# Retention stage: the turned heads copied by ScalarE, the last score unit copied by ScalarE and masked in place by GpSimd

## The chip, the cores and the metric

One core of a Trainium2 chip runs the whole program. The metric is the device time of one execution in microseconds (us), as the median of several runs; lower is better.

## The reference

The program is a small transformer forward pass over an input of 8 batches x 256 tokens x 256 features. It has ten stages in a row; the one that is changed is the retention of the second layer. Cut to what matters:

```python
q, k, v = jnp.split(x @ w_qkv, 3, axis=-1)          # then _xpos on q and k, 16 heads of 16 features
scores = jnp.einsum('bhtd,bhsd->bhts', q, k) * D ** (-0.5)
scores = scores * mask[None]                        # gamma ** (t - s) where t >= s, otherwise 0
y = jnp.einsum('bhts,bhsd->bhtd', scores, v)
yn = (yg - mu) / jnp.sqrt(var + EPS)                # per head; then * gn_weight + gn_bias
out = jax.nn.silu(x @ w_g) * yn
return out @ w_proj
```

## The kernel before

The stages run one after another, each as a pipeline over the 8 batches. Every engine has its own instruction list, written out by hand in the kernel, and the engines meet only at semaphores. In each stage a function `step(b, ...)` per engine gives the order of its instructions for batch `b`; batches before and after `b` appear in the same step, which is how the pipeline is staggered. An instruction that waits holds up everything behind it on its own engine.

In retention (`retain()` on each engine) the decay factor has already been folded into q and k, so that the mask left over is only causal: 1 where t >= s, otherwise 0, a 128 x 128 triangle called `causal`. One batch has 256 tokens, that is two tiles of 128, and 16 heads, taken four at a time: four score units, `q` = 0 to 3. Of the four 128 x 128 tiles of a head's transposed scores one is zero and is left out. So a unit has three PSUM banks of 128 x 512 (four heads each): tile (0,0), which needs the triangle; tile (0,1), which lies wholly in the past and needs none; tile (1,1), which needs the triangle. Even units use banks 0 to 2 and the first half of `probs`, odd units banks 3 to 5 and the second half.

The path of a unit:

- TensorE, `scores_T(b, p, q)` (L711): 12 matmuls, `rs_done` after each bank.
- VectorE, `mask(b, q, j)` (L1403): multiplies bank (j, j) by `causal` into `probs`; two per unit, `masked` after each.
- ScalarE, `past(b, q)` (L971): copies the middle bank into `probs`, `copied`.
- TensorE, `weigh(b, p, q)` (L600, in `values`): 16 matmuls of `probs` with the values, `pv_done`.
- ScalarE, `keep_heads(b, p, q, 1)` (L920): copies the sum out of bank 6.

When a batch has its four units, TensorE turns the heads with `turn_heads` (L585, four transposes for each token tile j, `o_turned`), VectorE copies each turned tile into `yc` with its own `keep_heads` (L1409, `heads_kept`), ScalarE squares it (L976), VectorE sums the squares and adds the epsilon (`variance`, L1414 and L1416), ScalarE takes the root (L980), and VectorE refines the reciprocal in five small steps of `refine` (L1424, L1427, L1430, L1433, L1438), which lie between the masks of units 0 and 1 two batches later. The last, L1438, sets `group_rstd_ready`. GpSimd then runs `gating` (L1692, L1694, L1696, L1698: four operations on 128 x 512 in a row), and sets `gated`.

TensorE's order around the last unit of a batch matters here: `weigh(b, p, 2)`, then `scores_T(b+1, p, 0)`, then `weigh(b, p, 3)`, then `scores_T(b+1, p, 1)`, the first turn of batch b, and so on. GpSimd's step is `augment(b+1)` (L1670, the copy of the next values), then `gating(b-2)`. The next stage, `output`, starts with copies of the gated rows (L1342).

Of the kernel before, what the change touches and what calls it, by code (L numbers as in the profile page):

```python
# [19 lines left out]
P = 128  # L20
NB, T, D = 8, 256, 256
H, HD = 16, 16
# [88 lines left out]
def macaron_kernel(nc, a, out, schedule=SCHEDULE):  # L111
    ctx = ExitStack()
    with ctx:
# [3 lines left out]
        def sem(name):  # L117
            return ctx.enter_context(nc.semaphore(name))
# [120 lines left out]
        def bank(i, *shape):  # L239
# [28 lines left out]
            sem(n) for n in ("s_done", "max_done", "m_step", "m_ready", "m_turned", "mT_ready", "st_done", "exp_done"))  # L268
        vaug_ready, pv_done, o_kept, o_turned, recip_done, normed = (
            sem(n) for n in ("vaug_ready", "pv_done", "o_kept", "o_turned", "recip_done", "normed"))  # L270
        rs_done, masked, copied, variance_step, heads_kept, squared, rooted, root_step, group_rstd_ready, gate_step, gated = (
            sem(n) for n in ("rs_done", "masked", "copied", "variance_step", "heads_kept", "squared",
                             "rooted", "root_step", "group_rstd_ready", "gate_step", "gated"))
# [159 lines left out]
        def _(pe):  # L433
# [268 lines left out]
            def retain():  # L702
                def scores_T(b, p, q):

                    for i, (kj, tj) in enumerate(((0, 0), (0, 1), (1, 1))):
                        if i == 0:
                            wait(pe, masked, b * 8 + (2 * q - 2))
                            wait(pe, copied, b * 4 + (q - 1))
                        for g in range(4):
                            rows, pair = slice(64 * (q // 2), 64 * (q // 2) + 64), 4 * (q % 2) + g  # L710
                            m = nc.tensor.matmul(bank(3 * (q % 2) + i, 4, P)[:, g, :],  # L711
                                                 stack[rows, b, pair, 1, kj * P:(kj + 1) * P],
                                                 stack[rows, b, pair, 0, tj * P:(tj + 1) * P], start=True, stop=True)
                        m.then_inc(rs_done, 1)

                def weigh(b, p, q):
                    pe.wait_ge(masked, b * 8 + (2 * q + 2))
                    pe.wait_ge(copied, b * 4 + (q + 1))
                    values(b, p, q, 1)

                pe.wait_ge(multiplied, 2 * NB * 3)
                pe.wait_ge(vg_kept, 3 * NB)

                def step(b, p):
                    if present(b):
                        stack_landed(pe, 1, b)
                        scores_T(b, p, 0)
                    if preceding(b):
                        weigh(b - 1, 1 - p, 3)
                    if not present(b):  # L730
                        turn_out(0, 0, 1)
                    if present(b):
                        scores_T(b, p, 1)
                    if preceding(b):
                        turn_heads(b - 1, 1 - p, 1, (0,))
                    if present(b):
                        weigh(b, p, 0)
                        scores_T(b, p, 2)
                    if preceding(b):
                        turn_heads(b - 1, 1 - p, 1, (1,))  # L740
                    if present(b):
                        weigh(b, p, 1)
                        scores_T(b, p, 3)
                        weigh(b, p, 2)
                unrolled(step)
# [70 lines left out]
        def _(act):  # L816
# [149 lines left out]
            def retain():  # L966
                def past(b, q):

                    act.wait_ge(rs_done, b * 12 + (3 * q + 2))
                    act.wait_ge(pv_done, b * QUADS + (NB * QUADS + q - 1))  # L970
                    nc.scalar.activation(probs[:, q % 2, 0, :, P:T], bank(3 * (q % 2) + 1, 4, P), ACT.Copy).then_inc(copied, 1)  # L971

                def square(b, p, j):

                    act.wait_ge(heads_kept, b * 2 + (j + 1) + START)
                    nc.scalar.activation(ysq[:, j], yc[:, p, j], ACT.Square).then_inc(squared, 1)  # L976

                def root_of_variance(b):
                    act.wait_ge(variance_step, b * 3 + 3)
                    nc.scalar.activation(groot, gve, ACT.Sqrt).then_inc(rooted, 1)  # L980

                def step(b, p, h):
                    if present(b):
                        past(b, 0)
                    if preceding(b):
                        keep_heads(b - 1, 1 - p, 3, 1)
                    if present(b):
                        past(b, 1)
                        keep_heads(b, p, 0, 1)
                    if present(b):  # L990
                        past(b, 2)
                    if preceding(b):
                        square(b - 1, 1 - p, 0)
                    if present(b):
                        keep_heads(b, p, 1, 1)
                        past(b, 3)
                    if not present(b):
                        first_keep_out(1)
                    if preceding(b):
                        square(b - 1, 1 - p, 1)  # L1000
                    if present(b):
                        keep_heads(b, p, 2, 1)
                    if preceding(b):
                        root_of_variance(b - 1)


                nc.scalar.activation(sc(29), ident[:, 0:1], ACT.Sqrt)
                act.wait_ge(low_done, 2 * NB)
                pipeline(act, step)
# [68 lines left out]
        def _(dve):  # L1078
# [318 lines left out]
            def retain():  # L1397
# [5 lines left out]
                    V.tensor_tensor(probs[:, q % 2, j, :, 0:P], bank(3 * (q % 2) + 2 * j, 4, P),  # L1403
                                    causal.unsqueeze(1).to_broadcast([P, 4, P]), ALU.mult).then_inc(masked, 1)

                def keep_heads(b, p, j):

                    dve.wait_ge(o_turned, b * 2 + (2 * NB + j + 1) + START)
                    V.tensor_copy(yc[:, p, j], bank(7, H, 32)[:, :, 0:HD]).then_inc(heads_kept, 1)  # L1409

                def variance(b):
                    for j in range(TT):
                        dve.wait_ge(squared, b * 2 + (j + 1))
# [26 lines left out]
                def step(b, p, h):  # L1440
                    two_back = not isinstance(b, int) or b >= 2
                    if isinstance(b, int) and b == NB:
                        first_fetches(1)
                    for i in range(4):
                        if present(b):
                            mask(b, i // 2, i % 2)
                        if two_back:
                            refine(b - 2, p, i)
                    if two_back:
                        refine(b - 2, p, 4)  # L1450
                    if preceding(b) and present(b - 1):
                        keep_heads(b - 1, 1 - p, 0)
                    if present(b):
                        mask(b, 2, 0)
                        mask(b, 2, 1)
                    if preceding(b) and present(b - 1):
                        keep_heads(b - 1, 1 - p, 1)
                    if present(b):
                        mask(b, 3, 0)
                        mask(b, 3, 1)  # L1460
                    if preceding(b) and present(b - 1):
                        variance(b - 1)
                dve.wait_ge(in_causal, 16)
# [127 lines left out]
        def _(pool):  # L1591
# [89 lines left out]
            def retain():  # L1681
                def gating(b, p):

                    y = yc[:, p].rearrange("p j h d -> p j (h d)")
                    yh = yc[:, p].rearrange("p j h d -> p (j h) d")
                    rstd_all = grstd[:, p].rearrange("p j h -> p (j h)").unsqueeze(2).to_broadcast([P, TT * H, HD])

                    def for_both(w):
                        return w.unsqueeze(1).to_broadcast([P, TT, D])

                    pool.wait_ge(group_rstd_ready, b + 1)
                    G.tensor_tensor(yh, yh, rstd_all, ALU.mult).then_inc(gate_step, 1)  # L1692
                    pool.wait_ge(gate_step, b * 3 + 1)
                    G.tensor_tensor(y, y, for_both(gnw), ALU.mult).then_inc(gate_step, 1)  # L1694
                    pool.wait_ge(gate_step, b * 3 + 2)
                    G.tensor_tensor(y, y, for_both(gnb), ALU.add).then_inc(gate_step, 1)  # L1696
                    wait_apart(pool, gate_step, b * 3 + 3)
                    G.tensor_tensor(vout[:, tiles(b), :], y, silug[:, tiles(b), :], ALU.mult).then_inc(gated, 1)  # L1698

                augment(0, 0, 1)  # L1700
                def step(b, p, h):
                    if following(b) and present(b):
                        augment(b + 1, 1 - p, 1)
                    if isinstance(b, int) and b == 1:
                        pool.wait_ge(in_gn, 32)
                    if not isinstance(b, int) or b >= 2:
                        gating(b - 2, p)
                pipeline_by_two(pool, step, lead=2, end=NB + 2)

            def gate(r):  # L1710
# [80 lines left out]
```

## Time and profile before

| | |
|---|---|
| median of 3 runs | 693.2 us (693.2, 693.45, 687.03) |
| the profiled execution | 694.54 us, its span 692.7 us |
| retention stage in the span | about 530 to 607 us |
| mean granted TensorE clock | 0.934 of full speed |

The span is the part that the profiler sees; the execution around it adds about 2 us. Times in the rows below count from the start of the span. The granted clock of TensorE is 1.00 at 2.4 GHz and 0.50 at 1.2 GHz.

### The profile page before, as it was taken

What the parts mean: (1) busy time and instruction counts of PE and PEld (TensorE: products, weight loads), DVE (VectorE), ACT (ScalarE), POOL (GpSimd) and SP (SyncE); (2) the same over time, 40 slices, a digit from 0 to 9 for tenths busy, and PEclk for the clock granted to TensorE, in tenths of its full rate; (3) what the DMA queues carried; (4) which work ended last, traced back from release to release, by engine and by line L of the source; (5) the groups of instructions that cost most, each with busy time, mean ns of one, the idle gap of its engine ahead of it and who ended that gap; (6) DMA issues with size and microseconds to landing.
All of it is one profiled execution on the core that took longest, in us unless ns stands there. A gap on an engine that the chain in (4) does not pass through costs nothing.

```text
span 692.7 us, 13018 instructions
## 1 busy us (share of the span) xinstructions
PE 555.3 (80%) x4500; PEld 398.0 (57%) x4500; DVE 496.2 (72%) x1120; ACT 329.6 (48%) x548; POOL 239.2 (35%) x210
## 2 busy tenths in 40 slices
PE   2689867886888888787599898978996999878883
PEld 1478746663444444465478765567884666566551
DVE  4988557887767776327668589967763579966995
ACT  4567802321766566732667724432334346522542
POOL 1233104566000000000223037625664065662772
PEclk9899989997899999999989999989997589999997
DMA  8500001545000000002200001112446000010223
GB/s 294 175 0 0 1 0 33 140 133 159 25 1 2 1 1 2 1 23 67 92 1 0 0 4 43 45 32 61 123 137 166 2 2 2 2 37 1 70 75 99
DMA packets 41840, 35.58 MB, mean 51 GB/s; under 512 B 3392, under 2 KB 38592, under 8 KB 41792
## 3 DMA queue, kind: packets, MB, share of 16 engines
q1 hardware_dynamic: 40256, 30.75, 14.8%
q0 software_dynamic: 1536, 4.20, 2.1%
q8 instruction: 30, 0.49, 0.3%
q14 instruction: 18, 0.15, 0.1%
HBM read 16.06 MB, written 2.10 MB: 26 GB/s over the span
## 4 chain that ended last, share of the span: by engine, by line
PE 32%; DVE 32%; issue 18%; POOL 8%; ACT 7%; DVEq 1%; DMA 1%; SPq 0%; POOLq 0%; ACTq 0%
DVE turned_x L1214 7%; PE ps L600 6%; DVE mx L1301 6%; PE ps L470 3%; POOL ropes L1651 3%; PE ps L513 3%; PE ps L761 3%; DVE found L1500 3%; PE ps L585 3%; POOL rstd L1597 3%; PE ps L711 2%; PE ps L534 2%; PE ps L440 2%; PE ps L485 2%; DVE top L1492 2%
## 5 line engine op out<-in xcount | busy, mean ns | idle before, releaser
L1597 POOL TENSOR_TENSOR rstd<-ve,powers 128x2 f32<-128x2 f32 x48 | 36.2, 753 | 217.7 <-DVE ve L1206 203.2
L933 ACT ACTIVATE work<-ps,small 128x1024 f32<-128x1024 f32 x64 | 71.1, 1114 | 40.3 <-PE ps L636 40.2
L1301 DVE TENSOR_REDUCE mx<-ps 128x2 f32<-128x512 f32 x128 | 80.6, 683 | 13.2 <-PE ps L513 12.6
L470 PE MATMUL ps<-late 128*128 128x256 f16 x512 | 67.3, 296 | 22.5 <-DVE late L1234 21.6
L600 PE MATMUL ps<-work,vaug 128*32 128x256 f32 (+1 forms) x1024 | 69.1, 391 | 11.2 <-DVE work L1403 5.6
L470 PEld LDWEIGHTS ps<-late 128*128 128x128 f16 x512 | 52.8, 106 | 35.7 <-issue 22.1
L440 PE MATMUL ps<-ident,turned_x 128*128 128x128 f32 x192 | 32.0, 292 | 46.9 <-DVE turned_x L1214 33.4
L1214 DVE TENSOR_SCALAR turned_x<-x,mv,rstd 128x256 f32<-128x256 f32 (+1 forms) x72 | 55.1, 805 | 20.0 <-POOL rstd L1597 20.0
L839 ACT ACTIVATE stacks<-ps,b1s 128x256 f32<-128x256 f32 x128 | 51.5, 468 | 36.0 <-PE ps L470 35.5
L1243 DVE SCALAR_TENSOR_TENSOR stacks<-stacks,small 128x1024 f16<-128x1024 f32 x32 | 48.5, 1515 | 25.6 <-ACT stacks L847 25.6
L485 PE MATMUL ps<-late,stacks 128*128 128x256 f16 x512 | 61.9, 276 | 5.8 <-DVE x L1252 5.8
L513 PE MATMUL ps<-stacks 64*128 64x256 f16 x256 | 48.3, 286 | 19.0 <-DVE mx L1301 14.2
L534 PE MATMUL ps<-turned_x,wqk 128*128 128x256 f32 x256 | 62.5, 390 | 0.0
L1403 DVE TENSOR_TENSOR work<-ps,mT 128x512 f32<-128x512 f32 x64 | 42.3, 679 | 21.5 <-PE ps L711 15.5
L485 PEld LDWEIGHTS ps<-late,stacks 128*128 128x128 f16 x512 | 50.5, 99 | 12.4 <-DVE x L1252 6.4
L440 PEld LDWEIGHTS ps<-ident,turned_x 128*128 128x128 f32 x192 | 21.8, 146 | 61.2 <-DVE turned_x L1214 31.1
L1670 POOL COPY vaug<-vouts 128x512 f32 (+1 forms) x16 | 9.7, 611 | 123.6 <-PE ps L600 123.6
L534 PEld LDWEIGHTS ps<-turned_x,wqk 128*128 128x128 f32 x256 | 48.3, 195 | 7.0 <-issue 1.2
L629 PE MATMUL ps<-stacks 64*128 64x256 f16 x256 | 51.1, 279 | 1.1 <-ACT work L933 1.1
L636 PE MATMUL ps<-mT,late 64*128 64x256 bf16 x256 | 51.0, 278 | 0.0
L600 PEld LDWEIGHTS ps<-work,vaug 128*32 128x32 f32 x1024 | 29.4, 117 | 37.5 <-issue 16.4
L1651 POOL TENSOR_TENSOR ropes<-work,ropes 128x1024 f16<-128x1024 f32 x16 | 34.1, 2133 | 39.2 <-ACT ropes L893 39.2
(133 smaller groups left out, 1150.4 us busy)
## 6 DMA issues: line engine op xcount, KB each, us to landing
stacks<-ropes SPq DMA_DIRECT2D x128, 128.0 KB, 2.4
table<-in_c_tables SPq DMA_DIRECT2D x4, 512.0 KB, 7.8
out_x<-x SPq DMA_DIRECT2D x8, 256.0 KB, 2.2
x<-in_L_attn_x SPq DMA_DIRECT2D x1, 1792.0 KB, 12.7
wqkv<-in_L_attn_w_qkv SPq DMA_DIRECT2D x2, 768.0 KB, 7.0
stacks<-in_w1T SPq DMA_DIRECT2D x1, 1024.0 KB, 5.1
stacks<-in_w2T SPq DMA_DIRECT2D x1, 1024.0 KB, 6.5
vouts<-in_gatewT SPq DMA_DIRECT2D x1, 626.0 KB, 7.4
```

The source lines that it names most:

```text
L440: m = nc.tensor.transpose(tr_bank[:, k, j * P:(j + 1) * P], xn[:, p, j, k * P:(k + 1) * P], ident[:])
L470: m = nc.tensor.matmul(bank(1 + q, 2, T)[:, f2, :], w1q[:, k, ft * P:(ft + 1) * P], xx[:, p, k, :], start=(i == 0), stop=(i == 2 * KT - 1))
L485: m = nc.tensor.matmul(bank(5 + j)[:, 0:D], hx[:, p, ft, j * P:(j + 1) * P], w2q[:, ft, :], start=(ft == 0 and hx is hh), stop=(ft == FT - ...
L513: m = nc.tensor.matmul(bank(base + e, 2, T)[:, i, :], stack[rows, b, pair, 0, j * P:(j + 1) * P], stack[rows, b, pair, 1, :], start=True, ...
L534: m = nc.tensor.matmul(bank(1 + 2 * p + which, KT, T)[:, c, :], wqk[:, k, which, c, :], xT[:, p, k, :], start=(k == 0), stop=(k == KT - 1))
L600: m = nc.tensor.matmul(bank(6)[32 * g:32 * g + 32, cols], vaug[:, p, j, h, :], rhs, start=(j == 0), stop=(j == TT - 1), tile_position=(0, ...
L839: m = nc.scalar.activation(hf[:, p, ft, :], bank(1 + q, 2, T)[:, f2, :], ACT.Gelu, bias=b1s[:, ft:ft + 1], scale=1.0 / XN_SCALE)
L933: nc.scalar.activation(probs[:, q % 2, j], ps[:, 2 + 2 * j:4 + 2 * j, :].rearrange("p a (b n) -> p (a b) n", b=2), ACT.Exp, scale=sc(S_SCA ...
L1214: m = V.tensor_scalar(xn[:, p, j, :], x[:, tile(b, j), :], mv[:, p, j, 0:1], rstd[:, p, j:j + 1], ALU.subtract, ALU.mult)
L1301: V.tensor_reduce(mx[:, p, j, 8 * e + pair:8 * e + pair + 2], bank(base + e, 2, T), AX.X, ALU.max).then_inc(max_done, 1)
L1597: G.tensor_tensor(rstd[:, p, :], ve[:, p, :], powers[:], ALU.pow).then_inc(rstd_ready, 1)
L1651: G.tensor_tensor(rope[:, :, 0:4:3, :], turn1[:, b % 2].rearrange("q w c t -> q c w t"), rope[:, :, 1:3, :], ALU.subtract).then_inc(low_do ...
```

## The change

VectorE loses two jobs in retention. Its `keep_heads` goes to ScalarE as `heads`. The two masks of unit 3 of each batch go: ScalarE's `last_unit` copies all three banks of that unit into `probs` unmasked, in two instructions (banks 3 and 4 in one, bank 5 in the other), and GpSimd's new `mask_late` multiplies the two diagonal tiles by the triangle in place, in one instruction on 128 x 1024. On TensorE `weigh(b, p, 3)` waits for the new semaphore `masked_late`. The computed result is the same.

```diff
                 def weigh(b, p, q):
-                    pe.wait_ge(masked, b * 8 + (2 * q + 2))
-                    pe.wait_ge(copied, b * 4 + (q + 1))
+                    if q < 3:
+                        pe.wait_ge(masked, b * 6 + (2 * q + 2))
+                        pe.wait_ge(copied, b * 4 + (q + 1))
+                    else:
+                        pe.wait_ge(masked_late, b + 1)
                     values(b, p, q, 1)
...
+                def last_unit(b):
+
+                    act.wait_ge(rs_done, b * 12 + 12)
+                    act.wait_ge(pv_done, b * QUADS + (NB * QUADS + 2))
+                    nc.scalar.activation(probs[:, 1, 0].rearrange("p g (i t) -> p g i t", i=2),
+                                         ps[:, 3:5, :].rearrange("p i (g t) -> p g i t", g=4), ACT.Copy)
+                    nc.scalar.activation(probs[:, 1, 1, :, 0:P], bank(5, 4, P), ACT.Copy).then_inc(copied, 1)
+
+                def heads(b, p, j):
+
+                    if j == 0:
+                        wait(act, gated, b - 1)
+                    act.wait_ge(o_turned, b * 2 + (2 * NB + j + 1) + START)
+                    nc.scalar.activation(yc[:, p, j], bank(7, H, 32)[:, :, 0:HD], ACT.Copy).then_inc(heads_kept, 1)
+
...
                     if present(b):
                         past(b, 1)
+                    if preceding(b):
+                        heads(b - 1, 1 - p, 0)
+                    if present(b):
                         keep_heads(b, p, 0, 1)
-                    if present(b):
                         past(b, 2)
                     if preceding(b):
                         square(b - 1, 1 - p, 0)
+                        heads(b - 1, 1 - p, 1)
                     if present(b):
                         keep_heads(b, p, 1, 1)
-                        past(b, 3)
+                        last_unit(b)
...
-                    if preceding(b) and present(b - 1):
-                        keep_heads(b - 1, 1 - p, 0)
                     if present(b):
                         mask(b, 2, 0)
                         mask(b, 2, 1)
-                    if preceding(b) and present(b - 1):
-                        keep_heads(b - 1, 1 - p, 1)
-                    if present(b):
-                        mask(b, 3, 0)
-                        mask(b, 3, 1)
                     if preceding(b) and present(b - 1):
                         variance(b - 1)
...
+                def mask_late(b):
+
+                    pool.wait_ge(copied, b * 4 + 4)
+                    late_probs = probs[:, 1, :, :, 0:P]
+                    G.tensor_tensor(late_probs, late_probs, causal.unsqueeze(1).unsqueeze(1).to_broadcast([P, TT, 4, P]),
+                                    ALU.mult).then_inc(masked_late, 1)
...
                     if not isinstance(b, int) or b >= 2:
                         gating(b - 2, p)
+                    if present(b):
+                        mask_late(b)
```

GpSimd's step in retention is now: `augment(b+1)`, `gating(b-2)`, `mask_late(b)`.

## Rows read from the trace of the kernel before

**Rows 1.** The page: busy time, share of the span and instructions of each engine.

```profile
PE 555.3 (80%) x4500; PEld 398.0 (57%) x4500; DVE 496.2 (72%) x1120; ACT 329.6 (48%) x548; POOL 239.2 (35%) x210
```

**Rows 2.** Windows: busy time of each engine, then granted clock, DMA share, GB/s.

```profile
340.00:345.00 5.00, 1.15 (x11) 0.78 (x8) 0.58 (x2) 1.07 (x2) 1.18 (x2) 1.00 0.00 0
345.00:350.00 5.00, 3.00 (x15) 2.09 (x16) 4.86 (x11) 0.84 (x2) 0.79 (x1) 0.57 0.00 0
...
395.00:400.00 5.00, 2.10 (x20) 1.64 (x19) 3.51 (x9) 1.58 (x3) 0.00 (x0) 1.00 0.00 0
...
535.00:540.00 5.00, 5.00 (x56) 3.36 (x52) 2.15 (x4) 1.96 (x4) 0.00 (x0) 0.50 0.20 55
...
565.00:570.00 5.00, 5.00 (x48) 2.90 (x40) 2.52 (x7) 1.38 (x3) 4.09 (x4) 0.50 0.00 0
...
580.00:585.00 5.00, 3.71 (x62) 2.53 (x61) 4.93 (x13) 2.14 (x5) 2.15 (x3) 1.00 0.01 3
```

**Rows 3.** Timeline of one step at full clock: start, us, engine, line, [idle before <-releaser].

```profile
577.50 0.86 PE L600 MATMUL ps<-work,vaug 128*32 128x256 f32 x16
...
578.29 0.84 PE L711 MATMUL ps<-stacks 64*128 64x128 f16 x12
...
578.81 1.29 DVE L1403 TENSOR_TENSOR work<-ps,mT 128x512 f32<-128x512 f32 x2 [0.49 <-PE ps L711]
...
579.06 0.86 PE L600 MATMUL ps<-work,vaug 128*32 128x256 f32 x16
...
580.68 1.27 POOL L1698 TENSOR_TENSOR vouts<-table,late 128x512 f32 x1 [0.35 <-POOL table L1696]
580.79 1.20 DVE L1416 TENSOR_SCALAR table<-table 128x32 f32<-128x32 f32 x1
...
583.41 0.68 DVE L1403 TENSOR_TENSOR work<-ps,mT 128x512 f32<-128x512 f32 x1
...
585.18 1.06 POOL L1692 TENSOR_TENSOR table<-table 128x512 f32<-128x512 f32 x1 [2.67 <-DVE table L1438]
...
589.21 1.27 POOL L1698 TENSOR_TENSOR vouts<-table,late 128x512 f32 x1 [0.26 <-POOL table L1696]
589.39 0.86 PE L600 MATMUL ps<-work,vaug 128*32 128x256 f32 x16
```

**Rows 4.** Timeline of a step at low clock, TensorE.

```profile
535.60 1.46 PE L711 MATMUL ps<-stacks 64*128 64x128 f16 x12
...
539.82 1.51 PE L600 MATMUL ps<-work,vaug 128*32 128x256 f32 x16
...
542.64 1.11 PE L585 MATMUL ps<-ident,turned_x 128*128 128x128 f32 x4
...
553.22 1.17 PE L600 MATMUL ps<-work,vaug 128*32 128x256 f32 x16
```

**Rows 5.** Groups by line, 430 to 640 us: busy us, mean ns | idle before.

```profile
L1403 DVE TENSOR_TENSOR work<-ps,mT 128x512 f32<-128x512 f32 x64 | 42.3, 679 | 21.5 <-PE ps L711 15.5 <-POOL ropes L1651 5.8
...
L971 ACT ACTIVATE work<-ps 128x512 f32<-128x512 f32 x32 | 19.0, 598 | 6.7 <-PE ps L711 5.0 <-POOL ropes L1651 0.7
L1645 POOL TENSOR_TENSOR work<-work 128x1024 f32<-128x1024 f32 x8 | 18.7, 2342 | 1.1 <-DVE work L1314 1.1
...
L1694 POOL TENSOR_TENSOR table<-table,gns 128x512 f32<-128x512 f32 x8 | 10.3, 1282 | 0.6
...
L1409 DVE COPY table<-ps 128x256 f32<-128x256 f32 x16 | 6.7, 419 | 1.9 <-PE ps L585 1.9
```

**Rows 6.** The page, costliest groups: ScalarE on two PSUM banks.

```profile
L933 ACT ACTIVATE work<-ps,small 128x1024 f32<-128x1024 f32 x64 | 71.1, 1114 | 40.3 <-PE ps L636 40.2
```

**Rows 7.** Timeline at the end of retention.

```profile
606.18 0.86 PE L600 MATMUL ps<-work,vaug 128*32 128x256 f32 x16 [0.69 <-ACT turned_x L920]
606.28 1.07 DVE L1416 TENSOR_SCALAR table<-table 128x32 f32<-128x32 f32 x1
...
609.25 1.06 POOL L1692 TENSOR_TENSOR table<-table 128x512 f32<-128x512 f32 x1 [1.94 <-DVE table L1438]
```

More of the change, by code:

```diff
@@ L270, in macaron_kernel @@
             sem(n) for n in ("vaug_ready", "pv_done", "o_kept", "o_turned", "recip_done", "normed"))
+        masked_late = sem("masked_late")
         rs_done, masked, copied, variance_step, heads_kept, squared, rooted, root_step, group_rstd_ready, gate_step, gated = (
@@ L706, in scores_T @@
                         if i == 0:
-                            wait(pe, masked, b * 8 + (2 * q - 2))
+                            wait(pe, masked, b * 6 + max(2 * q - 2, 0))
                             wait(pe, copied, b * 4 + (q - 1))
@@ L1404, in mask @@
                                     causal.unsqueeze(1).to_broadcast([P, 4, P]), ALU.mult).then_inc(masked, 1)
-                def keep_heads(b, p, j):
-                    dve.wait_ge(o_turned, b * 2 + (2 * NB + j + 1) + START)
-                    V.tensor_copy(yc[:, p, j], bank(7, H, 32)[:, :, 0:HD]).then_inc(heads_kept, 1)
                 def variance(b):
@@ L1698, in gating @@
                     G.tensor_tensor(vout[:, tiles(b), :], y, silug[:, tiles(b), :], ALU.mult).then_inc(gated, 1)
+                def mask_late(b):
[3 more added lines that the diff above has]
+                                    ALU.mult).then_inc(masked_late, 1)
+                pool.wait_ge(in_causal, 16)
                 augment(0, 0, 1)
```

## The prediction

> **What bounds the kernel now.** I read the engine shares first [rows 1]: TensorE is busiest and VectorE next, but shares over ten stages say little about one stage, so I went on to windows of the retention stage. There TensorE runs at two levels. From 535 to 540 its granted clock is 0.50, that is 1.2 GHz, it is busy for all of the window, and VectorE for 2.15 of 5 us [rows 2]: here TensorE alone sets the pace. From 580 to 585 the clock is 1.00, TensorE is busy for 3.71 us and VectorE for 4.93 [rows 2]: here VectorE does. So relief for VectorE can buy something only in the second kind of stretch.
>
> The timelines give the length of a step, measured between the weighings of unit 3 of two neighbouring batches. At low clock it is 553.22 - 539.82 = 13.4 us [rows 4], made of four pairs of weighing and scores (542.64 - 539.82 = 2.82 each) and two turns (13.4 - 11.28 = 2.12, 1.06 each). At full clock a pair is 579.06 - 577.50 = 1.56 [rows 3]; a turn at twice the speed is about 0.59 (estimate: half of 1.06 and a little), so TensorE's own work is 4 x 1.56 + 2 x 0.59 = 7.4 us. The gating starts give what the step really is: 585.18 here, and POOL's last operation ends 5.30 us later (589.21 + 1.27 = 590.48) [rows 3]. Over the last six steps, from the weighing at 553.22 to the one at 606.18 [rows 4, 7], the kernel takes 52.96 us, 8.8 per step, with one fall of the clock inside (565 to 570 at 0.50 [rows 2]).
>
> **The change part by part.** Off VectorE in each step: two masks of 679 ns and two copies of 419 ns [rows 5], 2.2 us. A quarter of the masks, so 16 of 64 and all 16 copies. Were nothing else late, a full-clock step could shrink from 8.8 at most to TensorE's 7.4.
>
> Onto ScalarE in each step: the two head copies (about 0.42 each, as on VectorE), and for unit 3 a copy of two banks at 1114 ns (the nearest row is the two-bank activation [rows 6]) and one of one bank at 598 ns [rows 5], in place of one at 598. ScalarE has room, but the 1.11 + 0.60 = 1.71 us of the last unit start only when all three banks are scored, and now lie in front of a wait.
>
> Onto GpSimd: one multiply on 128 x 1024 f32. The trace has no such in-place masked one. Its nearest rows are L1645, the same size from SBUF to SBUF, at 2342 ns, and L1694, half the size with a broadcast operand, at 1282 ns, twice that being 2564 [rows 5]. Below, L1692 takes 1.06 for half the size [rows 3], so 2.12. I take 2.34, as size and kind are the same, with 2.12 and 2.56 as ends; over eight batches that is less than 2 us to either side.
>
> The question is where this multiply lies. It stands behind `gating(b-2)` on GpSimd, and TensorE's weighing of unit 3 waits for it, and behind that wait all of TensorE's list: the scores of the next unit, the turns, everything. I call M the end of the late mask of batch b and follow what must happen before the end of the next one.
>
> *Route over GpSimd, full clock.* The weighing starts 0.2 after M, the scores of unit 1 follow it by 0.79 (578.29 - 577.50), VectorE's first mask of a unit starts 0.52 after its scores (578.81 - 578.29), and the gating starts 1.77 after the first mask of unit 1 (585.18 - 583.41), since the refining steps lie between these masks. Then the gating, 5.30, and the late mask, 2.34, with some 0.05 between. Sum 0.2 + 0.79 + 0.52 + 1.77 + 5.30 + 0.05 + 2.34 = 11.0 us [rows 3, 5].
>
> *Route over ScalarE, full clock.* After M TensorE does three pairs and two turns until unit 3 is scored: 0.2 + 3 x 1.56 + 2 x 0.59 = 6.1; then some 0.2 to start, 1.71 on ScalarE, 0.1, and 2.34: 10.4 us. So the route over GpSimd is the longer one, and a full-clock step is 11.0 instead of 8.8. TensorE works for 7.4 of them and stands still for 3.6 us in one piece.
>
> *Low clock.* The ScalarE route is 0.2 + 3 x 2.82 + 2 x 1.06 + 0.2 + 1.71 + 0.1 + 2.34 = 15.1 us [rows 4, 5, 6] against 13.4: TensorE stands still for 1.7 us in each step. The other route is 0.2 + about 1.45 + 0.65 + 2.1 + 5.30 + 0.05 + 2.34 = 12.1 and is hidden.
>
> VectorE does not gain from its free time either. L1416, a small operation, took 1.20 us at 580.79 and ended 0.04 after GpSimd's L1698 (580.68 + 1.27) [rows 3]; it did the same at 606.28 [rows 7]. It will now meet the late mask and end with it. I charge nothing for this, since what follows it, 585.18 - 581.99 = 3.2 us up to the gating, is about as long as the 3.3 from M already counted.
>
> The Trainium skill (SBUF — State Buffer, Who interferes with whom) says that VectorE and GpSimd share one pair of ports, that the first holds it for its whole instruction and the other fully blocks, and that a VectorE operation with two SBUF inputs is caught too. On L1416 the trace agrees. By that rule L1427, with two SBUF inputs, would also wait for the copy of `augment`, an estimated 0.3 us more in each step, 1.8 in all; the sum leaves it out.
>
> **The sum.** Steps 0 and 1 have no gating. Unit 3 of batch 0 is scored at 535.60 + 1.46 = 537.1; with 0.15, 1.71, 0.1, 2.34 and 0.2 its weighing starts at 541.6 instead of 539.82, +1.7. Step 1 is at low clock, another 1.7: +3.4. Then six steps, which took 52.96:
> - all at full clock: 66.0, +13.0
> - half at low clock: 3 x 11.0 + 3 x 15.1 = 78.3, +25.3
> - all at low clock: 90.6, +37.6
>
> At the end 1.3 comes back: GpSimd's gating of batch 6 started 609.25 - 606.18 = 3.07 after the last weighing; now L1416 ends with the late mask, and 609.25 - (606.28 + 1.07) = 1.9 later, that is 1.7 after the weighing, the gating starts [rows 7]. So the three sums are +15, +27 and +40.
>
> Which of them depends on the clock. After TensorE stood nearly still from 340 to 345 (1.15 us busy) the clock fell to 0.57; after 395 to 400 with 2.10 busy it stayed [rows 2]. The same view in half-microsecond windows shows four places, once the kernel has begun, where TensorE stood still for 3.5 us or more (from 96.5, 341, 456 and 526), and the clock fell at all four; of the nine where it stood still for some 2.5 us it fell at four. In retention a fall also lasts long: it is at 0.50 from before 535 to after 550, though TensorE is never idle. A full-clock step now has a piece of 3.6 us, so I expect a fall in most of them, and a low stretch of several us after each, often a step long. I take half the steps as low. On the profiled execution, 694.54, that is 721.5, and on the median of 693.2, which lies 1.3 below it, 720.
>
> The Trainium skill (TensorE: Matmul & The Clock Gate, HAM oscillation) says that a loop which leaves TensorE waiting for its operand in each round falls back each time and starts every round cold. By it none of the six steps would be at full clock throughout, and the time would lie between this forecast and that of the second rival below.
>
> **Rivals.**
> - *The clock holds as before* (+15, 708 to 709). For it: after 580 to 585, where TensorE was also waiting, it stayed at 1.00 [rows 2]. Against it: those idle pieces are below 1.5 us, not 3.6.
> - *The clock stays low for the whole of retention* (+40, 733). For it: 535 to 540 has TensorE busy throughout at 0.50, and the new kernel gives it less to do. Against it: it did come back, once after some 28 us and once after 7.
> - *The late mask is partly hidden* (up to +7, within 1%). It needs a full-clock step of 9.6 or less, 1.4 below my sum, so a gating that begins earlier or a mask well below 2.12. Only the first is thinkable: if the wait for the first mask of unit 1 were not the last one.
> - *The other side: VectorE's relief shows and nothing takes its place.* The place is the full-clock step, with VectorE at 4.93 of 5 us [rows 2]; the price is 8.8 - 7.4 = 1.4 at most for six steps, about -8, 685. It decides this way only if the late mask ends before TensorE reaches the weighing, 1.56 after the last scores. But 1.71 + 2.34 = 4.05 us lie in between even with GpSimd free. Only overlap that I can't see would give it.
>
> **How the numbers follow.** Mixed clock, +20 to +35: 0.42. Clock as before, +7 to +20: 0.29. Low throughout, above +35: 0.16. Within 1% (about 7 us, what a measurement of this kernel can tell from no change, with runs from 687 to 693.5): 0.09. Faster: 0.04. The range reaches from 702, the low end of the clock-as-before case with the cheap mask, to 735, the low-clock case. Slower by over 1%: 0.87.
>
> **What would show it.** In the new profile TensorE's L600 must show one long wait per step for GpSimd's masking line, about 3.6 us at full and 1.7 at low clock. The late mask is 2.1 to 2.6 us and starts right as the gating's last operation ends. Gating starts are 11 to 15 us apart instead of 8.5 to 11. L1416 ends with the late mask. ScalarE's two copies are 1.1 and 0.6. Windows of retention show 0.50 more often than before; outside retention nothing changes. I am wrong if the late mask runs before the gating's end, if it is much shorter than 2.1, or if the clock holds through pieces of 3.6 us.

## The result and the profile after

The changed kernel takes 729.6 us in the median of four runs (720.56 to 734.11) against 693.33 (687.03 to 712.83). The ratio is 1.0467, with a 95% interval of 1.0302 to 1.0633: slower, by some 32 us. The ratio here and below leaves out runs in which TensorE's clock was lower than in the fastest ones of the same kernel, here two of the changed kernel's four (734.11 and 732.71). The profiled execution took 720.56 us with a span of 718.7, the one before 694.54, so the comparison of the two traces has to explain 26.0 us.

First the groups by line of the kernel after, 430 to 660 us (busy us, mean ns | idle before, releaser):

```profile
L601 PE MATMUL ps<-work,vaug 128*32 128x128 f32 (+1 forms) x512 | 41.1, 460 | 25.3 <-POOL work L1714 19.7 <-DVE work L1425 5.6
L1425 DVE TENSOR_TENSOR work<-ps,mT 128x512 f32<-128x512 f32 x48 | 32.0, 679 | 33.1 <-PE ps L712 27.0 <-POOL ropes L1661 5.8
...
L1714 POOL TENSOR_TENSOR work<-work,mT 128x1024 f32<-128x1024 f32 x8 | 18.7, 2343 | 27.5 <-ACT work L983 27.5
...
L1433 DVE TENSOR_SCALAR table<-table 128x32 f32<-128x32 f32 x8 | 12.5, 1564 | 0.3
...
L981 ACT ACTIVATE work<-ps 128x1024 f32<-128x1024 f32 x8 | 8.2, 1024 | 4.7 <-PE ps L712 4.7
...
L990 ACT ACTIVATE table<-ps 128x256 f32<-128x256 f32 x16 | 6.1, 382 | 9.0 <-PE ps L586 9.0
```

L1714 is the new late mask, 2343 ns. L981 is ScalarE's two-bank copy, L990 its head copy. The first line is the result in short: TensorE's weighing now stands idle for GpSimd's L1714 for 19.7 us. VectorE's masks (L1425), 48 instead of the 64 of [rows 5], have saved 10 us of work and now wait 27.0 us for TensorE instead of 15.5. And GpSimd in turn waited 27.5 us for L983, ScalarE's last copy.

One step in the timeline of the kernel after (start, us, engine, line, [idle before <-releaser]):

```profile
572.75 1.27 POOL L1708 TENSOR_TENSOR vouts<-table,late 128x512 f32 x1 [0.26 <-POOL table L1706]
573.17 0.86 PE L601 MATMUL ps<-work,vaug 128*32 128x256 f32 x16
573.36 1.02 ACT L981 ACTIVATE work<-ps 128x1024 f32<-128x1024 f32 x1 [0.35 <-PE ps L712]
573.96 0.84 PE L712 MATMUL ps<-stacks 64*128 64x128 f16 x12
574.28 0.59 ACT L983 ACTIVATE work<-ps 128x512 f32<-128x512 f32 x1
...
574.95 2.34 POOL L1714 TENSOR_TENSOR work<-work,mT 128x1024 f32<-128x1024 f32 x1 [0.92 <-ACT work L983]
...
575.66 1.67 DVE L1433 TENSOR_SCALAR table<-table 128x32 f32<-128x32 f32 x1
...
577.34 1.51 PE L601 MATMUL ps<-work,vaug 128*32 128x256 f32 x16 [2.54 <-POOL work L1714]
```

The reader should see the chain of handovers: unit 3 is scored, ScalarE copies it (573.36 to 574.87), GpSimd masks it (to 577.29), and only then does TensorE's weighing at 577.34 start, 2.54 us late. GpSimd's gating (L1708) had ended at 574.02, 0.92 us before the mask: it was not what the mask waited for. The weighing at 573.17 lasted 0.86, the one at 577.34 lasted 1.51: between the two the clock fell. L1433, the small VectorE operation of [rows 7] then called L1416, ends at 577.33 with the mask.

Windows of the same stretch (busy time of PE, PEld, DVE, ACT, POOL, then granted clock, DMA share, GB/s):

```profile
545.00:550.00 5.00, 2.51 (x48) 1.75 (x40) 2.10 (x3) 2.65 (x5) 2.28 (x1) 1.00 0.00 0
550.00:555.00 5.00, 4.88 (x44) 3.05 (x48) 3.33 (x10) 2.23 (x5) 1.53 (x3) 0.51 0.02 5
555.00:560.00 5.00, 5.00 (x51) 3.25 (x44) 1.71 (x3) 2.23 (x5) 4.01 (x4) 0.50 0.01 3
560.00:565.00 5.00, 2.46 (x40) 1.71 (x41) 2.40 (x3) 2.41 (x5) 2.34 (x1) 0.84 0.00 0
565.00:570.00 5.00, 5.00 (x48) 2.90 (x40) 2.92 (x9) 2.05 (x4) 1.81 (x3) 0.50 0.02 3
570.00:575.00 5.00, 4.80 (x76) 3.50 (x72) 1.61 (x3) 3.77 (x8) 3.75 (x4) 0.95 0.00 0
575.00:580.00 5.00, 2.66 (x28) 1.79 (x28) 4.07 (x7) 1.86 (x6) 2.90 (x2) 0.74 0.00 0
```

Each window in which TensorE is busy for only about half is followed by one at 0.50 or 0.51, the last of these too (580 to 585). The late masks end at 537.4, 550.1, 564.7, 577.3, 591.9, 604.6, 619.2 and 631.8: steps of 12.6 and 14.6 us in turn. One window for each whole stage, from the first weighing to the last, sums it up, first before, then after:

```profile
531.34:606.18 74.84, 69.43 (x912) 46.23 (x913) 57.69 (x126) 37.12 (x81) 31.69 (x30) 0.80 0.06 16
```

```profile
527.67:631.86 104.19, 84.45 (x913) 54.67 (x913) 51.04 (x98) 49.52 (x103) 51.67 (x38) 0.68 0.04 11
```

The stage is 29.35 us longer. By these two lines TensorE stands idle for 14.3 us more (19.74 against 5.41) and needs 15.0 us more for the same matmuls (84.45 against 69.43), since the clock is at 0.68 instead of 0.80. The rest up to 26.0 lies outside: the first weighing came 3.67 earlier (the instructions ahead of it are the same, and over the kernels of this study that start lies anywhere from 527.7 to 536.8), and what follows the last one took 0.3 longer. For this reason the stage's length, from one profiled execution each, is what the experiments are compared by, next to the ratios.

### The profile page after: what moved, and what is told of

The parts are those of the page before. It is cut to its first block, busy times and chain, and to the rows that moved or that the text cites. A ratio compares the mean times of both kernels' runs of the same rounds, so it can differ in the third digit from the quotient of the medians.

```text
span 718.7 us, 13003 instructions
## 1 busy us (share of the span) xinstructions
PE 569.0 (79%) x4500; PEld 405.6 (56%) x4500; DVE 487.5 (68%) x1088; ACT 342.5 (48%) x572; POOL 260.3 (36%) x218
## 3 DMA queue, kind: packets, MB, share of 16 engines
q1 hardware_dynamic: 40256, 30.75, 14.3%
## 4 chain that ended last, share of the span: by engine, by line
PE 34%; DVE 26%; issue 18%; POOL 12%; ACT 7%; DVEq 1%; DMA 1%; POOLq 0%; SPq 0%; ACTq 0%
DVE turned_x L1236 6%; PE ps L601 6%; DVE mx L1323 5%; PE ps L471 5%; PE ps L765 4%; PE ps L486 4%; PE ps L514 3%; POOL ropes L1661 3%; DVE found L1510 3%; POOL work L1714 3%; PE ps L441 2%; PE ps L586 2%; POOL rstd L1607 2%; PE ps L535 2%; DVE top L1502 2%
## 5 line engine op out<-in xcount | busy, mean ns | idle before, releaser
L601 PE MATMUL ps<-work,vaug 128*32 128x256 f32 (+1 forms) x1024 | 75.7, 422 | 30.3 <-POOL work L1714 19.7
L471 PE MATMUL ps<-late 128*128 128x256 f16 x512 | 65.7, 292 | 22.5 <-DVE late L1256 21.4
L1236 DVE TENSOR_SCALAR turned_x<-x,mv,rstd 128x256 f32<-128x256 f32 (+1 forms) x72 | 57.0, 831 | 22.4 <-POOL rstd L1607 22.4
L486 PE MATMUL ps<-late,stacks 128*128 128x256 f16 x512 | 63.4, 279 | 5.8 <-DVE x L1274 5.8
L601 PEld LDWEIGHTS ps<-work,vaug 128*32 128x32 f32 x1024 | 31.1, 125 | 60.8 <-POOL work L1714 21.3
L1425 DVE TENSOR_TENSOR work<-ps,mT 128x512 f32<-128x512 f32 x48 | 32.0, 679 | 33.1 <-PE ps L712 27.0
```

Source lines behind the costliest of these rows:

```text
L471: m = nc.tensor.matmul(bank(1 + q, 2, T)[:, f2, :], w1q[:, k, ft * P:(ft + 1) * P], xx[:, p, k, :], start=(i == 0), stop=(i == 2 * KT - 1))
L486: m = nc.tensor.matmul(bank(5 + j)[:, 0:D], hx[:, p, ft, j * P:(j + 1) * P], w2q[:, ft, :], start=(ft == 0 and hx is hh), stop=(ft == FT - ...
L601: m = nc.tensor.matmul(bank(6)[32 * g:32 * g + 32, cols], vaug[:, p, j, h, :], rhs, start=(j == 0), stop=(j == TT - 1), tile_position=(0, ...
L1236: m = V.tensor_scalar(xn[:, p, j, :], x[:, tile(b, j), :], mv[:, p, j, 0:1], rstd[:, p, j:j + 1], ALU.subtract, ALU.mult)
```

## The experiments

Each was run beside the kernel before on the same chip.

**The head copies alone.** Kernel before, with only this part of the change:

```diff
+                    if preceding(b):
+                        heads(b - 1, 1 - p, 0)      # ScalarE; the second one after square(b - 1, 1 - p, 0)
...
-                        keep_heads(b - 1, 1 - p, 0) # VectorE, and the second one
```

> The kernel before with only the head copies moved to ScalarE; all masks stay on VectorE. Theory (the late mask stands alone in TensorE's path and is the whole cost): no wait of TensorE for GpSimd, VectorE has 0.84 us less per step, so 0 to 7 us faster than before (8 steps of at most 0.84), ratio 0.99 to 1.00. Rival (the head copies on ScalarE, with their two waits in the middle of its list, delay the copies that TensorE needs): 5 to 15 us slower than before, ratio 1.01 to 1.02.

Measured: median 692.34 us (686.0 to 702.52, 4 runs) beside 690.7 (685.4 to 698.28, 12 runs). The four lie in two pairs, 686.0 and 686.19, 698.48 and 702.52, so no difference can be measured; a few us either way stay open. The stage in the profiled run takes 68.9 us, so the rival's delay isn't there:

```profile
528.65:597.56 68.91, 64.70 (x913) 43.70 (x914) 52.58 (x112) 41.76 (x95) 31.52 (x29) 0.86 0.07 18
```

That it is 5.9 us shorter than before is mostly the clock: the trace before has a step of 11.85 us, at low clock from 564 to 571, and this one has none.

**The late mask alone.** Changed kernel with the head copies back on VectorE.

```diff
-                        heads(b - 1, 1 - p, 0)      # ScalarE, and the second one
...
+                        keep_heads(b - 1, 1 - p, 0) # VectorE, and the second one
```

> The changed kernel with the head copies back on VectorE. Theory: the step is set by the last unit's copies and the late mask, so it stays within 5 us of the changed kernel, ratio to before 1.04 to 1.06, with TensorE's weighing waiting for GpSimd eight times. Rival (the head copies matter): 8 us or more below the changed kernel.

Measured: 726.21 us, ratio 1.0505 (1.0443 to 1.0568). The stage is the changed kernel's to 0.2 us:

```profile
527.99:632.33 104.34, 84.15 (x912) 54.34 (x913) 56.55 (x112) 44.61 (x89) 51.71 (x38) 0.68 0.04 11
```

As expected, so the whole slowdown belongs to the last unit. The interval of this ratio is narrower than the changed kernel's, so it serves below as a second measure of the same cost.

**No late mask.** ScalarE's last unit stays, GpSimd's multiply goes (unit 3 is left unmasked).

```diff
-                        pe.wait_ge(masked_late, b + 1)
+                        pe.wait_ge(copied, b * 4 + 4)
...
-                        mask_late(b)
```

> The changed kernel without the late mask: unit 3 stays unmasked (this part of the computation is left out) and its weighing waits for ScalarE's copies alone. Theory: a full-clock step falls to 0.2 + 3 x 1.56 + 2 x 0.59 + 0.2 + 1.71 = 8.0 us, a low-clock one to TensorE's 13.4; 0 to 8 us faster than before, ratio 0.99 to 1.00, and fewer falls of the clock. Rival (ScalarE's 1.71 us, not GpSimd's 2.34, is what TensorE waits for): ratio 1.02 or more.

Measured: 698.08 us, ratio 1.0107 (1.0066 to 1.0148). So removing the mask takes away most of the growth, but not all, and the 0.99 to 1.00 that was expected was missed on the slow side. The stage, in the slowest of the nine runs (702.35):

```profile
535.58:614.09 78.51, 72.54 (x912) 48.28 (x913) 40.83 (x97) 48.90 (x103) 32.60 (x30) 0.77 0.05 15
```

VectorE has 17 us less work here than before, and the stage is 3.7 us longer. Of this some 1.6 us is clock: it has two steps of 13.4 us at low clock, where the trace before has one of 13.4 and one of 11.85. For the other 2.1, in the five steps at full clock, the timeline shows a wait that my reasoning had not:

```profile
577.37 1.02 ACT L981 ACTIVATE work<-ps 128x1024 f32<-128x1024 f32 x1 [0.35 <-PE ps L712]
...
578.29 0.59 ACT L983 ACTIVATE work<-ps 128x512 f32<-128x512 f32 x1
...
578.77 0.42 ACT L995 ACTIVATE table<-table 128x256 f32<-128x256 f32 x1
579.08 0.48 ACT L924 ACTIVATE turned_x<-ps,small 128x256 f32<-128x256 f32 x1
...
579.70 0.86 PE L601 MATMUL ps<-work,vaug 128*32 128x256 f32 x16 [0.88 <-ACT turned_x L924]
```

The weighing of unit 3 also needs bank 6 emptied of unit 2, by ScalarE's `keep_heads` (L924), and that stands behind both copies of the last unit (1.6 us, where the kernel before had one copy of 0.6) and a squaring. So the full-clock steps here are 8.34 to 9.30 us, where the kernel before has 7.72 to 8.77.

**The late mask twice.** Repeating it changes nothing in the result.

```diff
                     G.tensor_tensor(late_probs, late_probs, ..., ALU.mult).then_inc(masked_late, 1)
+                    pool.wait_ge(masked_late, b * 2 + 1)
+                    G.tensor_tensor(late_probs, late_probs, ..., ALU.mult).then_inc(masked_late, 1)
```

> The changed kernel with the late mask done twice in a row (the second changes nothing in the result). Theory: nothing covers it, so each of the eight steps is 2.34 us and a gap longer: 19 to 21 us above the changed kernel, ratio to before 1.07 to 1.09. Rival (part of GpSimd's work is hidden, or the clock has already lost all it can): under 12 us above the changed kernel.

Measured: 752.84 us, ratio 1.0876 (1.0805 to 1.0946). By the ratios that is some 28 us above the changed kernel and 26 above the late mask alone, more than the 19 to 21 expected. One step of 15.31, then six of 17.17 to 17.23 us:

```profile
534.53:665.10 130.57, 98.27 (x912) 62.40 (x913) 59.62 (x99) 50.12 (x104) 70.61 (x46) 0.53 0.03 9
```

26.4 us more in the stage: 18.7 for eight masks, and the rest, it seems, as the clock is now at 0.53, low almost throughout. The prediction's low-clock route, 15.1, plus 2.34 is 17.4; measured 17.2.

**Half the late mask.** VectorE masks tile (0,0) of unit 3 from PSUM again, ScalarE's two copies are of one bank each, GpSimd multiplies 128 x 512. The weighing of unit 3 waits for both masks.

```diff
+                        mask(b, 3, 0)                                   # VectorE
...
-                    nc.scalar.activation(probs[:, 1, 0].rearrange(...), ps[:, 3:5, :].rearrange(...), ACT.Copy)
+                    nc.scalar.activation(probs[:, 1, 0, :, P:T], bank(4, 4, P), ACT.Copy)
...
-                    late_probs = probs[:, 1, :, :, 0:P]
+                    late_probs = probs[:, 1, 1, :, 0:P]
```

> The changed kernel with only one of the two diagonal tiles of unit 3 masked late, on 128 x 512; VectorE masks the other from PSUM as before, and ScalarE's two copies are of one bank each. Theory: 2.34 becomes 1.27 and 1.71 becomes 1.20, so the path is 1.6 us shorter; at low clock the step falls from 15.1 to the 13.5 that TensorE needs, and the stage loses half or more of its growth: 13 to 20 us below the changed kernel, ratio to before 1.01 to 1.03. Rival (the wait for GpSimd costs by being there, not by its length): within 6 us of the changed kernel.

Measured: 711.14 us, ratio 1.0288 (1.0212 to 1.0365). By the ratios that is 12 us below the changed kernel and 15 below the late mask alone, at the low end of the 13 to 20 expected and beyond the rival's 6: the length of the path counts, not the wait as such. Of the seven steps one is 11.5 us, one 11.0 and five 9.9 to 10.1:

```profile
536.76:618.03 81.27, 68.47 (x912) 46.03 (x913) 51.32 (x107) 45.98 (x104) 43.14 (x38) 0.81 0.05 15
```

**More work of TensorE inside the wait.**

```diff
                         scores_T(b, p, 0)
+                        scores_T(b, p, 1)
                     if preceding(b):
                         weigh(b - 1, 1 - p, 3)
...
-                        scores_T(b, p, 1)
```

> The changed kernel with TensorE scoring unit 1 of the next batch before it waits for the late mask, so that 0.78 (full clock) to 1.4 us (low) of its work lies in the wait. Theory: each of seven steps is 0.8 to 1.4 us shorter, 6 to 10 us below the changed kernel, ratio to before 1.03 to 1.04. Rival (another chain, over GpSimd's gating, sets the step): within 3 us of the changed kernel.

Measured: 722.0 us, ratio 1.0432 (1.035 to 1.0514), 2.4 us below the changed kernel, where 6 to 10 were expected and the rival had up to 3; the interval excludes neither. The stage is 99.97 us, 4.2 shorter, but it began 4.6 us later, so that the two profiled executions differ by 0.4. Seven of the eight late masks waited for ScalarE; the one at 577.25, at full clock, followed the gating without idle time, and only there the rival's chain decided. The last three are 13.7 us each; in them the clock was at 1.00 only from 601.5 to 605 and from 615.5 to 619.

**The idle time filled.** TensorE transposes the identity into bank 7, which nobody reads then: in the pause in which retention starts, and ahead of each weighing of unit 3.

```diff
+                def fill(n):
+                    for i in range(n):
+                        nc.tensor.transpose(bank(7)[:, P * (i % 4):P * (i % 4) + P], ident[:], ident[:])
...
                     if preceding(b):
+                        wait(pe, heads_kept, b * 2 - 2)
+                        fill(16)
                         weigh(b - 1, 1 - p, 3)
...
                         scores_T(b, p, 1)
+                    if b == 0:
+                        fill(28)
```

> The changed kernel with idle TensorE time filled by transposes of the identity into bank 7, whose result nobody reads: 28 while retention starts, 16 ahead of each unit 3 weighing (at full clock 4.1 and 2.3 us). Theory (the wait costs twice, once as idle time and once by the low clock that follows): the clock stays at or near 1.00 and a step is the 11.0 us of the GpSimd route, so from the first weighing to the last about 7 x 10.9 + 6 = 83 us instead of 104, ratio to before 1.01 to 1.03. Rival (the clock is not what makes the steps 12.6 and 14.6 us long): no shorter than the changed kernel, ratio 1.045 or more.

Measured: 707.37 us, ratio 1.0223 (1.0145 to 1.0302): more work for TensorE, and by the ratios 17 us less time than the changed kernel. The clock is at 0.92 over the stage, which takes 87.1 us. It still fell at 535, after a pause of 2.4 us that the 28 did not fill. With 44 there:

> The changed kernel with 44 transposes where retention starts and 16 ahead of each unit 3 weighing. Theory: the clock at 1.00 throughout, every step from the third on 10.8 us with the late mask starting as the gating ends, the two before about 9.5 to 10.4, a stage of 80 to 83 us; ratio to before 1.01 to 1.02, and to the kernel before with the 44 transposes about 1.03: the pure cost of the wait. Rival (the filling itself delays the weighing): steps of 11.5 us or more, with the weighing waiting for nothing.

Measured: 703.22 us (699.01 to 706.5), beside only six runs of the kernel before that lie far apart (685.57 to 712.98), so that the median says little. The stage and its steps do:

```profile
534.89:618.10 83.21, 73.10 (x1041) 53.59 (x1041) 48.09 (x98) 49.34 (x104) 51.69 (x38) 0.98 0.06 15
```

```profile
581.33 1.28 POOL L1716 TENSOR_TENSOR vouts<-table,late 128x512 f32 x1 [0.26 <-POOL table L1714]
...
581.62 1.97 PE L730 MATMUL ps<-ident 128*128 128x128 f32 x16
...
582.57 2.37 POOL L1722 TENSOR_TENSOR work<-work,mT 128x1024 f32<-128x1024 f32 x1
...
584.99 0.86 PE L601 MATMUL ps<-work,vaug 128*32 128x256 f32 x16 [1.41 <-POOL work L1722]
```

Here the clock is held, but for 597.5 to 601 and the last weighing, and the other route decides: the late mask starts as the gating (L1716) ends, with no idle time, for five of the eight late masks. Of the seven steps four are 10.72 to 10.79 us, two are 11.2 and 11.6, the latter with the fall of the clock; the prediction had 11.0. The first, 10.1, has no gating in front; there the mask waits for ScalarE, and the prediction had 10.4 for that route. The fill ends 1.4 us before the weighing, so it is not what delays it.

**The start of retention filled, nothing in the steps.** The changed kernel with the 44 alone:

> The changed kernel with the 44 transposes where retention starts and nothing in the steps. Theory (the long waits for the late mask are themselves followed by the low clock): the stage starts at 1.00 but the clock falls within its first two or three steps and again in later ones, so of the 104 us from the first weighing to the last only 3 to 10 go, ratio to before 1.03 to 1.045. Rival (only the idle time ahead of retention matters): the clock stays, the stage takes about 81 us, ratio 1.01 or less.

Measured: 723.94 us (721.16 to 725.5), the stage 103.3 us at 0.65: 0.9 us less than the changed kernel's, where 3 to 10 were expected. It started at 1.00, and in half-microsecond windows the clock fell at 540.5, after the first wait for the late mask, and again at 554, 581.5, 608.5 and 636, each time after such a wait:

```profile
532.24:635.51 103.27, 86.67 (x912) 56.50 (x913) 51.64 (x98) 49.79 (x103) 51.66 (x38) 0.65 0.04 12
```

```profile
540.00:540.50 0.50, 0.50 (x16) 0.30 (x9) 0.00 (x0) 0.12 (x1) 0.09 (x1) 0.85 0.00 0
540.50:541.00 0.50, 0.50 (x7) 0.50 (x6) 0.17 (x1) 0.35 (x1) 0.50 (x1) 0.50 0.00 0
```

The rival is out: without the pause at the start the changed kernel's own waits bring the clock down.

**The same on the kernel before**, with 28 and with 44 transposes:

> The kernel before with the same 28 transposes of the identity, into bank 7, in the idle time in which retention starts, and nothing else. Theory (TensorE idle for 5.5 us there is followed by the low clock, in which three steps take 13.4 instead of 8.5): the clock stays at 1.00 through retention, 8 to 13 us faster than before, ratio 0.981 to 0.988. Rival (the low clock comes from the kind of work in retention, not from the idle time ahead of it): it falls anyway, ratio 0.995 or more.

Measured: ratio 0.9862 (0.977 to 0.9955), but it rests on three runs of seven, which lie from 681.34 to 714.27, median 696.39. In the profiled one 2.4 us of the pause were left and the clock fell after it. Inconclusive by itself.

> The kernel before with 44 transposes of the identity in place of 28 where retention starts, since 28 took 3.3 us and left TensorE idle for another 2.4, after which the clock still fell. Theory (the idle time there is what is followed by the low clock): the clock stays at 1.00 in all of retention, the stage takes about 66 us from the first weighing to the last (7.75 steps of 8.5) instead of 75, 7 to 13 us faster than before, ratio 0.981 to 0.99. Rival (it falls anyway, by the kind of work in retention or by where it comes in time): a stage of 74 us or more and a ratio of 0.99 to 1.00.

With 44, measured: 684.17 us (681.94 to 685.87), ratio 0.9908 (0.9873 to 0.9944), at the small end of the gain that was expected. Faster than the kernel before by some 6 us, and the runs lie within 4 us where the kernel before beside it spreads from 687.87 to 704.28. The stage:

```profile
531.73:593.61 61.88, 56.43 (x913) 38.89 (x913) 56.55 (x126) 36.91 (x81) 31.65 (x30) 1.00 0.08 21
```

**With the head copies moved as well:**

> The same 44 transposes, with the head copies moved to ScalarE and all masks left on VectorE. Theory (VectorE bounds a full-clock step by 8.4 and a head copy is 0.42): with the clock at 1.00 the step is 7.7 to 8.4, so 0 to 5 us faster than the kernel with the 44 transposes alone, ratio to before 0.975 to 0.99. Rival (the head copies save nothing because TensorE and ScalarE then set the step): equal to the kernel with the transposes alone.

Measured: 683.22 us (681.87 to 684.33), ratio 0.9891 (0.9858 to 0.9923), the stage 60.56 us, 1.3 shorter. Its steps, all at full clock, are 7.41 to 8.45, against 7.41 to 8.75 without the move:

```profile
533.65:594.21 60.56, 56.40 (x913) 39.18 (x914) 51.96 (x112) 41.48 (x95) 31.45 (x29) 1.00 0.07 20
```

The two intervals overlap, so whether the head copies add anything is open. This is the fastest version found.

## Why the prediction was right or wrong, point by point

**What bounds the kernel: right as far as tested.** VectorE's relief is worth little. The head copies, with the clock at 1.00, gave 1.3 us of stage. Without the late mask VectorE had 17 us less work and the stage was no shorter; but there ScalarE's longer list held TensorE up, so what the masks of unit 3 would give with nothing in their place is not shown.

**Sizes of the new operations: right, the copies slightly too large.** The late mask was taken at 2.34 us and took 2.343; the two-bank copy at 1.11, it took 1.02; the head copy at 0.42, it took 0.38. The 0.3 us a step by which L1427 might wait for `augment`, which the sum left out, did not come: L1427, now L1444, took 0.17 to 0.19 in all eight steps. It did not meet that copy, so this is no test of the rule. In the kernel with the doubled mask it met the second multiply, took 1.11 and ended with it.

**The wait: right in place, not in size.** TensorE stands in front of the weighing of unit 3 in every step, and the late mask alone and the doubled mask show that this is the cause. About half of the growth of the stage is this idle time (14.3 us), the other half the same work at a lower clock (15.0). The wait was to be 3.6 us at full and 1.7 at low clock; the profile has 2.5 to 2.6 in six of eight, 1.2 in the first and 3.2 in the last. With the clock held and the pause filled it is 3.4 us from the last scores to the weighing (581.62 to 584.99), near the 3.6.

**Which route sets a step: wrong for the changed kernel.** The prediction had the GpSimd route, with the gating in front, as the longer one at full clock, 11.0 us. In the changed kernel the late mask waited for ScalarE all eight times. The price was sound, since with the clock held the step is 10.79 and the mask does follow the gating. What failed is the state for which it was priced: no step of the changed kernel ran at full clock throughout.

**The clock: right in kind, wrong in shape.** I took three of six steps at 11.0 and three at 15.1, a mean of 13.05. All six were mixtures, 14.6 and 12.6 in turn, mean 13.6, for 81.7 us from the second late weighing to the last, against the 78.3 of the sum: this term was 3.4 too small. The step before it was taken as low (15.1) and took 12.7, 2.4 too much. The two errors nearly cancel: growth of the stage 28.7 by the sum without its tail, 29.35 measured. The Trainium skill's statement (TensorE: Matmul & The Clock Gate, HAM oscillation) that a loop which waits in each round starts each round cold comes nearer to it than my mean of pure states: all eight weighings after the wait are at the low clock (1.44 to 1.51 us), and the six steps took 81.7 us, between the 78.3 of this sum and the 90.6 of steps that are all low. With the clock held the step went from 13.6 to 10.8.

**The tail: the start of the gating was right, the gain was not.** The gating of batch 6 started 1.88 us after the last weighing, predicted 1.7, before 3.07. But the clock fell at 632, and the part after the last weighing became 0.3 longer instead of 1.3 shorter.

**The size: too small, within the range.** Forecast +27 and a median of 720, measured 729.6. That the two profiled executions differ by 26 is in part luck: the changed one was the fastest of its four, the one before was slightly slower than its kernel's median. By the ratio it is +32, by the medians +36. I worked from one execution to the next, though the start of the stage alone moves by 9 us among the kernels of this study.

**What the change costs, split.** With the clock held in both, the stage is 83.2 against 61.9: 21.3 us is the path over ScalarE and GpSimd itself. Left to itself, the clock adds 21.0 to the changed kernel (104.2 against 83.2) and, in the one trace, 13.0 to the kernel before (74.8 against 61.9), so the other 8 of the growth is clock. These 8 are less than what the waits take: with only the start of the stage filled, the kernel before keeps its clock (61.9) and the changed kernel takes 103.3, 20.1 more than with the clock held. The kernel before loses part of this anyway, to the pause at the start.

**What I overlooked.** ScalarE's emptying of bank 6 behind the last unit (0.88 us of TensorE in most full-clock steps once the mask is gone). It lies inside the wait for the mask here, and would be next if the mask were made short.

## What to carry to other kernels

Work taken off the busiest helper engine is worth only what the next limit leaves; a handover through two further engines is priced by the whole path from the producer's last write to the consumer, here 1.5 us on ScalarE, 2.3 on GpSimd and some 0.5 between them, against the 1.6 us of TensorE's work (at full clock) that lay in the meantime. Price such a wait at both clock levels and expect the clock to move with it: a step is then a mixture, and an average of pure states is only a first guess. Where a stage starts after a pause, look at the granted clock of the whole stage; useless matmuls in that pause made the kernel before 0.9% faster and its runs alike.

## What the runs showed of the hardware

After the pause in which retention starts the clock came back late, with TensorE hardly idle by the profile: at 0.50 from the start of the stage to about 553 in the kernel before, and from 535.6 to 572 in the one without the late mask. A second low stretch of retention in the kernel before, 564 to 571, lasted 7 us. Elsewhere in the kernel before, low stretches ended after 3 to 7 us (301.5 to 304.5, 345.5 to 352.5), with one of 13.5 us (165 to 178.5). The 44 transposes, which left 0.64 us idle ahead of the first weighing, kept it at 1.00 for all of the stage:

```profile
525.00:530.00 5.00, 5.00 (x57) 4.90 (x55) 0.00 (x0) 2.55 (x3) 3.83 (x2) 1.00 0.49 131
530.00:535.00 5.00, 4.36 (x70) 3.17 (x72) 4.27 (x7) 2.90 (x6) 1.41 (x3) 1.00 0.71 196
535.00:540.00 5.00, 5.00 (x88) 3.51 (x81) 3.93 (x8) 2.91 (x6) 0.62 (x1) 1.00 0.36 99
540.00:545.00 5.00, 5.00 (x87) 3.41 (x85) 4.30 (x10) 3.68 (x10) 0.01 (x1) 1.00 0.02 5
```

The length of a pause alone did not decide whether the clock fell. In the kernel before it fell at 564 after one of 1.31 us:

```profile
563.88 0.91 PE L585 MATMUL ps<-ident,turned_x 128*128 128x128 f32 x4 [1.31 <-ACT turned_x L920]
```

In the changed kernel with filled waits it held through one of 1.80 us, at 563.4. Why the same matmuls hold the clock once it is high and take so long to raise it is not settled by these runs. A small VectorE operation ended with the GpSimd one that it met: L1433 took 1.67 us beside the late mask of 2.34 and as L1416 up to 1.20 beside the gating's 1.27, where alone it takes 0.18. In the changed kernel this cost nothing, since it lay off the path.
